# Keys' bias added by TensorE in its PSUM group, keys scaled and rounded from PSUM to int16

### What is the reference?

```python
def _fq_sym(x, axis):
    s = jnp.max(jnp.abs(x), axis=axis, keepdims=True) / 127.0
    s = jnp.maximum(s, 1e-08)
    q = jnp.clip(jnp.round(x / s), -127.0, 127.0) * s
    return x + jax.lax.stop_gradient(q - x)

kv = (cond @ Wkv + bkv).reshape(1, -1, 2, H, hd)     # cond: 2048 tokens x 512, H = 16, hd = 32
k, v = (kv[:, :, 0], kv[:, :, 1])
...
k = _fq_sym(k, axis=-1)                              # one scale per token and head
v = _fq_sym(v, axis=2)
attn = jnp.einsum('bhqd,bhkd->bhqk', q, k)
```

### What does the change do?

The keys' bias is loaded early on three partitions, split by GpSimd into three bf16 rows that add up to it, and added by TensorE as a fifth product of three rows (ones times the rows) that closes the tile's PSUM group. VectorE takes the greatest magnitude from PSUM, multiplies from PSUM by the reciprocal scale into an int16 tile (the conversion rounds), and multiplies that by the scale into the tile `k_work`. The bank is given back by that first multiply (`keys_scaled`). ScalarE no longer copies the context: TensorE reads `cT` itself. The load of `w_p`, which overwrites `cT`'s region, now waits for the last projection of keys instead of the last copy.

```diff
--- before.py
+++ after.py
@@ -61,7 +61,7 @@
         return m.x[:, first:first + tiles, :].rearrange("p t n -> p (t n)")
 
     m.earlier_tile = place(2).rearrange("p (o h k) -> p o h k", o=2, h=2)
-    m.keys_bias = place(3)
+    m.keys_bias, m.keys_ones = place(3).bitcast(BF16)[0:3, 0:D], place(3).bitcast(BF16)[0:3, D:D + P]
     m.w_e, m.w_q = (place(t, NC).rearrange("p (c n) -> p c n", c=NC) for t in (4, 8))
     m.b_p, m.b_f = place(12), place(15)
     m.own_T = m.x[:, 13:13 + NQ, :]
@@ -191,8 +191,9 @@
     m.choice = sb("choice", [P, 4, 2, P])
     m.v_top = sb("v_top", [P, D])
     work = sb("work", [P, 4096])[:]
-    m.ctx_stage, m.k_work = (work[:, at:at + 1024].rearrange("p (u n) -> p u n", u=2) for at in (0, 1024))
+    m.k_work = work[:, 1024:2048].rearrange("p (u n) -> p u n", u=2)
     m.k_work = [m.k_work[:, 0, :], m.k_work[:, 1, :], m.w_e[:, 1, :], m.w_e[:, 2, :]]
+    m.k_int = work[:, 0:512].bitcast(I16).rearrange("p (u n) -> p u n", u=2)
     m.k_parts = work[:, 2048:3584].bitcast(BF16).rearrange("p (u h s d) -> p u h s d", u=2, h=HEADS, s=3)
     m.s_drained = work.rearrange("p (u n) -> p u n", u=2)
     m.k_amax = work[:, 3840:3840 + 6 * HEADS].rearrange("p (u n) -> p u n", u=2)
@@ -207,6 +208,8 @@
     m.values_bias = keys[:, 0:D]
     m.magnitudes = keys[:, D:3 * D].rearrange("p (u n) -> p u n", u=2)
 
+    m.k_bias_given, m.k_bias_rest = keys[0:3, 1536:2048], keys[0:3, 6144:6656]
+    m.k_bias_parts = [keys[0:3, at:at + 256].bitcast(BF16) for at in (6656, 6912, 7168)]
     m.raw, m.quant = (keys[:, at:at + NC * D].rearrange("p (c n) -> p c n", c=NC) for at in (2048, 4096))
     m.keysT = [t.bitcast(BF16).rearrange("p (t h k) -> p t h k", t=NT // 2, h=HEADS)[0:3 * HD] for t in (keys[:], m.region_a[:])]
 
@@ -697,13 +700,13 @@
     choose_step = sem("choose_step")
     choose_pe = sem("choose_pe")
 
-    ctx_staged = sem("ctx_staged")
     keys_done = sem("keys_done")
     values_done = sem("values_done")
-    keys_taken = sem("keys_taken")
+    keys_scaled = sem("keys_scaled")
+    k_bias_loaded = sem("keys_bias_loaded")
+    k_bias_step = sem("keys_bias_step")
     values_taken = sem("values_taken")
     k_scale_step = sem("k_scale_step")
-    k_rounded = sem("k_rounded")
     k_rescaled = sem("k_rescaled")
     k_high = sem("k_high")
     k_rest = sem("k_rest")
@@ -807,6 +810,7 @@
 
     def sync(sp):
         sp.dma_start(m.values_bias, io["L1_xattn_bkv"][D:2 * D].partition_broadcast(P)).then_inc(values_bias_loaded, 16)
+        sp.dma_start(m.k_bias_given, io["L1_xattn_bkv"][0:D].partition_broadcast(3)).then_inc(k_bias_loaded, 16)
         sp.dma_start(m.raw, io["L1_ffn_weight"].rearrange("(c p) n -> p c n", p=P)).then_inc(weight_loaded, 16)
 
 
@@ -815,14 +819,13 @@
         sp.dma_start(m.w_e, io["L0_ffn_expert_w"].rearrange("(c p) n -> p c n", p=P)).then_inc(m.experts_loaded, 16)
         sp.dma_start(m.b_e, io["L0_ffn_expert_b"].unsqueeze(0)).then_inc(m.experts_loaded, 16)
         sp.dma_start(m.earlier_tile, io["earlier_tile"]).then_inc(chain_loaded, 16)
-        sp.dma_start(m.keys_bias, io["L1_xattn_bkv"][0:D].partition_broadcast(P)).then_inc(chain_loaded, 16)
         sp.dma_start(m.b_p, io["L1_xattn_bp"].partition_broadcast(P)).then_inc(query_loaded, 16)
         sp.dma_start(m.b_f, io["L1_ffn_bias"].partition_broadcast(P)).then_inc(query_loaded, 16)
         sp.dma_start(m.w_q, io["L1_xattn_Wq"].rearrange("(c p) n -> p c n", p=P)).then_inc(query_loaded, 16)
         sp.dma_start(m.b_q, io["L1_xattn_bq"].unsqueeze(0)).then_inc(query_loaded, 16)
 
 
-        sp.wait_ge(ctx_staged, 2 * NT)
+        sp.wait_ge(keys_done, NT)
         sp.dma_start(m.w_p, io["L1_xattn_Wp"].rearrange("(c p) n -> p c n", p=P)).then_inc(later_loaded, 16)
 
     def gpsimd(pool, tail):
@@ -834,6 +837,27 @@
             pool.wait_ge(v_rows_ready, 1)
             nc.gpsimd.tensor_tensor(m.values[:, t, :], m.values[:, t, :], m.v_top[:], ALU.mult).then_inc(scaled_there, 1)
 
+        def split_bias(given, rest, parts, loaded, step):
+
+            pool.wait_ge(loaded, 16)
+            nc.gpsimd.tensor_copy(parts[0], given).then_inc(step, 1)
+            pool.wait_ge(step, 1)
+            nc.gpsimd.tensor_tensor(rest, given, parts[0], ALU.subtract).then_inc(step, 1)
+            pool.wait_ge(step, 2)
+            nc.gpsimd.tensor_copy(parts[1], rest).then_inc(step, 1)
+            pool.wait_ge(step, 3)
+            nc.gpsimd.tensor_tensor(rest, rest, parts[1], ALU.subtract).then_inc(step, 1)
+            pool.wait_ge(step, 4)
+            nc.gpsimd.tensor_copy(parts[2], rest).then_inc(step, 1)
+            pool.wait_ge(step, 5)
+
+        def place_bias(rows, ones, parts, step):
+
+            for n in (2, 1, 0):
+                nc.gpsimd.tensor_copy(rows[0:n + 1], parts[n][0:n + 1]).then_inc(step, 1)
+                pool.wait_ge(step, 8 - n)
+            nc.gpsimd.memset(ones, 1.0).then_inc(step, 1)
+
         def split(t):
             k, parts = by_head(m.k_work[t % K_BUFFERS]), m.k_parts[:, t % 2]
 
@@ -848,11 +872,15 @@
             pool.wait_ge(k_high, 2 * t + 2)
             nc.gpsimd.tensor_tensor(parts[:, :, 2, :], k, parts[:, :, 1, :], ALU.subtract).then_inc(k_rest, 1)
 
+        split_bias(m.k_bias_given, m.k_bias_rest, m.k_bias_parts, k_bias_loaded, k_bias_step)
         for b in range(END):
             if b == MIX.stop - 2:
                 deviations(slice(0, EARLY), 2 * EARLY + 2)
             if b == MIX.stop - 1:
                 deviations(slice(EARLY, NT), 2 * NT + 2)
+            if b == SOFTMAX:
+                pool.wait_ge(normed, NT - NQ)
+                place_bias(m.keys_bias, m.keys_ones, m.k_bias_parts, k_bias_step)
             for step in tail.get(b, ()):
                 step()
             if b % 2 == 0 and 0 <= key_turn(b) - 2 < LAST:
@@ -865,18 +893,20 @@
             if n < NT:
                 out, column, done, taken = VALUES, D, values_done, values_taken
             else:
-                out, column, done, taken = KEYS, 0, keys_done, keys_taken
-            if half == 0:
-                pe.wait_ge(ctx_staged, n + 1)
-                if t >= 2:
-
-
-                    pe.wait_ge(taken, t - 1)
+                out, column, done, taken = KEYS, 0, keys_done, keys_scaled
+            if half == 0 and t >= 2:
+
+
+                pe.wait_ge(taken, t - 1)
             for c in (2 * half, 2 * half + 1):
                 for step in steps_at(2 * n + half, c % 2):
                     total(step)
-                last = nc.tensor.matmul(out[:, u, :], m.ctx_stage[:, u, c * P:(c + 1) * P], m.w_kv[:, c, column:column + D],
-                                        start=(c == 0), stop=(c == NC - 1))
+                last = nc.tensor.matmul(out[:, u, :], cT[:, c, t, :], m.w_kv[:, c, column:column + D],
+                                        start=(c == 0), stop=(c == NC - 1 and n < NT))
+            if half and n >= NT:
+                if t == 0:
+                    pe.wait_ge(k_bias_step, 9)
+                last = nc.tensor.matmul(out[:, u, :], m.keys_ones, m.keys_bias, start=False, stop=True)
             if half:
                 last.then_inc(done, 1)
 
@@ -974,7 +1004,7 @@
         def counts():
 
             pe.wait_ge(choose_step, 3)
-            pe.wait_ge(chain_loaded, 32)
+            pe.wait_ge(chain_loaded, 16)
             nc.tensor.matmul(COUNTS, m.same_expert[:], m.count[:, 1:4], start=True, stop=True)
             for half in range(2):
                 for other in range(2):
@@ -1161,18 +1191,10 @@
                 dve.wait_ge(tern, 6)
                 nc.vector.tensor_scalar(m.ternary[:], m.raw, -1.0, None, ALU.max).then_inc(tern, 1)
 
-        def take_keys(t):
-            if t >= K_BUFFERS:
-
-
-                dve.wait_ge(k_rest, 2 * (t - K_BUFFERS) + 2)
+        def scale_keys(t):
+
             dve.wait_ge(keys_done, t + 1)
-            nc.vector.tensor_tensor(m.k_work[t % K_BUFFERS], KEYS[:, t % 2, :], m.keys_bias, ALU.add).then_inc(keys_taken, 1)
-
-        def scale_keys(t):
-
-            dve.wait_ge(keys_taken, t + 1)
-            nc.vector.tensor_reduce(amax[t % 2], by_head(m.k_work[t % K_BUFFERS]), AX.X, ALU.max, apply_absolute_value=True).then_inc(k_scale_step, 1)
+            nc.vector.tensor_reduce(amax[t % 2], by_head(KEYS[:, t % 2, :]), AX.X, ALU.max, apply_absolute_value=True).then_inc(k_scale_step, 1)
             dve.wait_ge(k_scale_step, 3 * t + 1)
             if t >= 2:
 
@@ -1184,13 +1206,15 @@
 
         def round_keys(t):
 
-            k = m.k_work[t % K_BUFFERS]
+            k_int = by_head(m.k_int[:, t % 2, :])
             dve.wait_ge(k_scale_step, 3 * t + 3)
-            nc.vector.tensor_tensor(by_head(k), by_head(k), over_head(k_inv[t % 2]), ALU.mult).then_inc(k_rounded, 1)
-            dve.wait_ge(k_rounded, 2 * t + 1)
-            nc.vector.tensor_scalar(k, k, MAGIC, MAGIC, ALU.add, ALU.subtract).then_inc(k_rounded, 1)
-            dve.wait_ge(k_rounded, 2 * t + 2)
```

(28 more changed lines are left out.)

### What did one profiled run look like?

The page is one execution under the profiler, slowest core; times in us unless marked ns, Lnnn a source line. Parts: engine busy times, 40 slices in busy tenths (PEclk is TensorE's granted clock), DMA queues, the critical chain, the costliest instruction groups (busy, mean ns, idle before and its releaser), DMA issues. The chain is left out here.

```text
span 657.4 us, 8594 instructions; the slowest of 8 cores (646.4 to 657.4 us)
## 1 busy us (share of the span) xinstructions
PE 561.7 (85%) x3222; PEld 380.1 (58%) x3222; DVE 564.1 (86%) x840; ACT 286.3 (44%) x327; POOL 251.0 (38%) x159
## 2 busy tenths in 40 slices
PE   1487599999999999988899988969786599879975
PEld 1363488888888888875477333534343355556552
DVE  1498799999999999997973499999999998999932
ACT  1385232232323223214443122255565298999940
POOL 0258686766757666500110000165556601101100
PEclk9789699999999999997999899998989579999977
DMA  6835333534454453412006000000002000000000
GB/s 169 255 91 144 128 81 83 118 83 111 87 103 97 92 108 82 103 25 80 1 1 193 0 0 1 0 0 1 0 1 65 0 1 2 1 2 1 2 17 16
DMA packets 24045, 38.64 MB, mean 59 GB/s; under 512 B 3554, under 2 KB 8162, under 8 KB 24004
## 3 DMA queue, kind: packets, MB, share of 16 engines
q1 hardware_dynamic: 24004, 38.09, 23.6%
HBM read 37.39 MB, written 0.69 MB: 58 GB/s over the span
## 5 line engine op out<-in xcount | busy, mean ns | idle before, releaser
L512 POOL TENSOR_TENSOR sb_region_c<-sb_region_a,sb_region_b 128x2048 f32<-128x2048 f32 x31 | 116.3, 3753 | 54.2 <-DVE sb_kv_low L610 53.4
L594 PE MATMUL psum<-sb_kv_high,sb_windows_high 128*128 128x512 f32 x320 | 125.9, 393 | 9.0 <-DVE sb_kv_low L610 9.0
L878 PE MATMUL psum<-sb_region_d,sb_work 128*128 128x512 f32 x256 | 126.1, 623 | 6.4 <-DVE sb_work L1170 4.6
L548 ACT CAST sb_kv_high<-sb_region_c 128x2048 fp32r<-128x2048 f32 (+1 forms) x35 | 61.5, 1761 | 159.6 <-PE psum L594 147.6
L594 PE MATMUL psum<-sb_kv_low,sb_windows_high 128*128 128x512 f32 x320 | 125.5, 392 | 0.0
L594 PE MATMUL psum<-sb_kv_high,sb_windows_low 128*128 128x512 f32 x320 | 125.5, 392 | 0.0
L1668 DVE TENSOR_SCALAR_CACHE_REDUCE sb_work<-psum,sb_small 128x1024 f32<-128x1024 f32 x64 | 79.6, 1274 | 1.0 <-ACT sb_region_b L1924 0.6
L610 DVE TENSOR_TENSOR sb_kv_low<-sb_region_c,sb_kv_high 128x1792 fp32r<-128x1792 f32 (+1 forms) x34 | 76.7, 2255 | 2.0 <-ACT sb_kv_high L548 1.9
L878 PEld LDWEIGHTS psum<-sb_region_d,sb_work 128*128 128x128 f32 x256 | 46.0, 196 | 48.7 <-issue 48.5
L594 PEld LDWEIGHTS psum<-sb_kv_high,sb_windows_high 128*128 128x128 f32 x320 | 60.7, 190 | 22.9 <-issue 10.0
L646 DVE TENSOR_TENSOR sb_region_c<-psum,sb_turned_ctx 128x2048 f32<-128x2048 f32 x31 | 71.0, 2292 | 3.1 <-PE psum L594 0.4
(11 more groups left out here) (225 smaller groups left out, 857.6 us busy)
## 6 DMA issues: line engine op xcount, KB each, us to landing
sb_windows_high<-k_parts SPq DMA_DIRECT2D x32, 256.0 KB, 4.0
sb_windows_low<-k_parts SPq DMA_DIRECT2D x32, 256.0 KB, 4.6
sb_x<-x SPq DMA_DIRECT2D x4, 1024.0 KB, 12.7
sb_region_c<-ctx SPq DMA_DIRECT2D x16, 256.0 KB, 7.0
sb_turned_ctx<-ctx_turned SPq DMA_DIRECT2D x32, 128.0 KB, 2.0
sb_region_d<-L_xattn_Wkv SPq DMA_DIRECT2D x1, 2048.0 KB, 7.8
sb_keys<-L_ffn_weight SPq DMA_DIRECT2D x1, 1024.0 KB, 6.6
sb_x<-L_ffn_expert_w SPq DMA_DIRECT2D x1, 1024.0 KB
```

The costliest lines, as they stand in the source:

```text
L512: return engine.tensor_tensor(four(m.kv[:, g % 2, :])[:, cbs], v[:, cbs, g, :].unsqueeze(2).to_broadcast(shape), c[:, cbs, g, :].unsqueeze ...
L548: nc.scalar.copy(m.kv_high[:, u, lo * WIDE:hi * WIDE], m.kv[:, u, lo * WIDE:hi * WIDE]).then_inc(kv_high, 1)
L594: last = nc.tensor.matmul(m.psum[:, NC * u + lc, :], weights, rows[:, u, chunk], start=(mc == 0 and n == 0), stop=(mc == lc and n == len(p ...
L878: last = nc.tensor.matmul(out[:, u, :], m.ctx_stage[:, u, c * P:(c + 1) * P], m.w_kv[:, c, column:column + D], start=(c == 0), stop=(c == ...
```

### How long did it take before?

| | |
|---|---|
| median of 3 runs | 662.19 us (656.8 to 664.02) |
| profiled execution | 659.19 us; span of its slowest core 657.4 us (cores: 646.4 to 657.4) |
| granted TensorE clock, mean of each core | 0.938 to 0.955 |
| TensorE matmul busy | 561.7 us (85%) |
| VectorE busy | 564.1 us (86%) |
| ScalarE busy | 286.3 us (44%) |
| GpSimd busy | 251.0 us (38%) |

### What was predicted before the run?

VectorE bounded the sixteen key tiles; without 20.3 us of its work it needs about 82 us, but TensorE some 87 us, with waits about 89 us, 13 us less. From 662.2 us, with the runs' spread, that gave 648 us, range 641 to 656.

### Did it help?

New time over old: 0.9744, so faster.

The kernel after takes 642.3 us (median of 4 runs, 642.19 to 645.97) against 661.29 us for the kernel before on the same chip (4 runs): ratio 0.9744, 95% interval 0.9697 to 0.9791, or 14 to 20 us less. The forecast was 648 us, with a range of 641 to 656. Among the 26 fast runs of the kernel before that were made beside the experiments, the 14 in which two or more cores had a granted TensorE clock of 0.90 to 0.92 (the others 0.94 to 0.96) took 659.9 to 664.8 us and the other 12 took 655.8 to 659.6 us, median 657.7, while no run of the kernel after had such cores: against those 12 the gain is 15.4 us.

The account below looks back on a forecast made before the run.

Parts of the forecast that it names:

- The cause of the gain: Sixteen key tiles: VectorE bounds them; bias add (5.5 + 5.5 us) and rounding (5.1 + 4.2 us) go, 20.3 us in all.
- The staging copy: Context copy on ScalarE: it leaves ScalarE and is not on the path; no gain counted for it.
- The saved time reaches the end: After the key tiles: attention starts when the last key tile is done, so the 13 us saved reach the end.
- TensorE as the next limit: Key tiles: products 3.60 us, transposes 1.06 us and the bias product make about 5.0 us per tile, 80 us in all.
- The bias product: TensorE's added product in each key tile: estimated at 0.2 to 0.45 us from one projection record.
- The longer hold of a bank: Key tiles: PSUM's two banks are given back only after the multiply, so some waits appear; about 89 us expected.
- The rival by which the kernel would end slower: Key tiles: projection, scaling and transposes run one after the other, 7.4 instead of 6.4 us; kernel about 678 us; slower 0.04.
- The stretch from the first tile's reading to the last one's scaling: Sixteen key tiles: expected to take about 89 us, 13 us less than before.
- TensorE's work: Key tiles' stretch: 80 us for the keys, some 87 us with the queries' products that share it.
- the waits: Key tiles' stretch: with both engines nearly full and banks held until the multiply, some 87 us becomes about 89 us.
- VectorE's remaining work: Key tiles' stretch: magnitude and first multiply stay as long when reading PSUM; VectorE alone would need about 82 us.
- The sum: Whole kernel: from 662.2 us, with the key tiles' stretch 13 us shorter, to 648 us.

### Why was the prediction right, and what was off in it?

**The cause of the gain.** VectorE set the pace of the keys' stretch, and the change took two of its full-tile operations off each of the sixteen tiles: the bias add (11.0 us in all) and the rounding by adding and subtracting a constant (9.3 us). The stretch shrank from 110.4 to 96.0 us (medians of eight cores), which is 14.4 us of the 19 measured between the medians (interval 14 to 20). Each half alone gave about its own size: with the bias on TensorE and the rounding kept, 10.0 us; with the int16 rounding and the bias still on VectorE, 8.3 us, both against a kernel without the staging copy.

**The staging copy.** The prediction put it off the path. That holds: with the copy alone taken out, ScalarE is busy 17.4 us less and the kernel is the same within its interval (0.9941 to 1.0014).

**The saved time reaches the end.** The prediction had the attention start when the last key tile is done. From the first drained scores to the end it is 134.9 us on the slowest core of both profiles, and 134.3 before against 135.1 us after in the median of the eight cores, so at most about 0.8 us was given back.

**TensorE as the next limit.** The prediction expected 20.3 us of VectorE's work to go but only 13 us to reach the end, because TensorE, at about 5.0 us per tile, would come next. This is the step that made it right, and it was shown. Where TensorE is the limit, its bias products follow each other every 4.90 us (start us, duration us):

```profile
480.94 0.38 PE L909 MATMUL psum<-sb_x 3*128 3x512 bf16 x1
...
485.84 0.38 PE L909 MATMUL psum<-sb_x 3*128 3x512 bf16 x1
...
490.74 0.38 PE L909 MATMUL psum<-sb_x 3*128 3x512 bf16 x1
```

VectorE's busy time fell by 20.2 us while the stretch fell by 14.4 us, and the two halves' separate gains add up to 4.2 us more than the whole (18.6 with the copy's 0.3). VectorE now waits for TensorE, 6.7 us in 6 of the 16 tiles, where it had not waited before. A quarter of the keys' projection left out gave 3.2 us in the kernel after, and 0.2 us in the kernel before.

**The bias product.** It was estimated at 0.2 to 0.45 us. Its record is 0.384 us, and the next projection's record starts about 0.32 us after it does.

**The longer hold of a bank.** The rival by which the kernel would end slower, with projection, scaling and transposes one after the other, did not come about. The prediction also expected some waits because a PSUM bank is given back only after the multiply. TensorE's wait for a bank did not grow but fell, from 6.4 us in 5 tiles to 3.3 us in 2 (engine, line waiting, line waited for, us, times, longest; L878 and L904 are the projection, L1170 the bias add and L1211 the multiply that give the bank back). Before:

```profile
PE psum L878 <- DVE sb_work L1170: 4.6, 3, 2.8
...
PE psum L878 <- DVE sb_x L1170: 1.8, 2, 1.4
```

and after:

```profile
PE psum L904 <- DVE sb_work L1211: 3.3, 2, 2.1
```

The four records of the projection behind the longer of the two waits (start us, duration us, in brackets the wait):

```profile
433.94 3.66 PE L904 MATMUL psum<-sb_region_d,sb_region_b 128*128 128x512 f32 x4 [2.05 <-DVE sb_work L1211]
```

They took 3.66 us, where four others take 1.88 to 1.98 us at a granted clock of 1.00. TensorE had been busy without a pause from 409 to 431.9 us, at a granted clock of 1.00; behind the wait it was 0.53, near the lower of TensorE's two levels (1.2 and 2.4 GHz). So this wait was followed by a further loss of about 1.7 us. A third bank for the keys was not tried, so what the two waits cost in the end stays open.

**What was off.** The stretch from the first tile's reading to the last one's scaling was forecast at 89 us and measured 88.6 us, against 101.9 us before: 13.3 us, where 13 had been forecast. That it came so close is in part luck, for two terms were off and cancelled. The windows of the two stretches, before and after (from and to, us, then busy us and records of TensorE, its weight loads, VectorE, ScalarE and GpSimd; TensorE's granted clock, DMA share and GB/s):

```profile
414.10:516.00 101.90, 81.83 (x399) 42.25 (x400) 97.22 (x164) 53.14 (x62) 56.32 (x46) 0.93 0.04 11
...
411.40:500.00 88.60, 82.85 (x406) 41.22 (x407) 77.39 (x130) 45.57 (x48) 57.30 (x45) 0.97 0.03 10
```

TensorE's work was forecast at 87 us, and the waits at 2 us more. TensorE was busy for 82.9 us and idle for 5.75 us: 3.3 us for the bank and 2.5 us, near the end, for GpSimd's split of a late tile. VectorE's remaining work came out as the prediction had it, 19.8 us less busy where 20.3 us were removed, but not because its parts stayed as they were. The first multiply, which had read two tiles from SBUF in 628 to 1424 ns, takes 627 to 692 ns from PSUM; the second, still from SBUF, went the other way, from 0.72 us in the mean to 0.85 us.

The time came out 6 us below the point, at 642.3 us, and this the mechanism does not explain. The medians differ by 19.0 us and the stretch gives 14.4 of them. The sum started from 662.2 us, one median, while the next set of before gave 661.3 us, and the faster 12 of 26 further runs of it have a median of 657.7 us, 15.4 us above the kernel after. What makes the other runs of before slower, in which stretch, and whether the change ends that, no run shows. In the two profiles, 3.0 of the 16.8 us are a difference in when the slowest core reaches the keys, nearly all of it there before the first projection starts; no run ties it to the change.

### What carries over to other kernels?

Count the work that a change takes off the engine that sets a stretch, and then add up the next engine's work for the same stretch, tile by tile, side work included. The larger of the two sums bounds the stretch from below, and where they come close, waits add to it: here VectorE was left with 77 us and TensorE with 83 us, and the stretch took 88.6 us. Before moving an operation to a second engine, see that its own sum leaves room; here 20 us came off one engine, and 14 us came off the stretch. A copy on an engine that nobody waits for was worth nothing by itself here, though its busy time was 17.4 us.

### What did the runs show of the hardware?

VectorE's operations that read a tile from PSUM kept their length beside a busy GpSimd, and multiplies that read two from SBUF did not. In the kernel after, on one core, the form, count and min/median/max ns, with the first and last start:

```profile
L1197 DVE TENSOR_REDUCE sb_work<-psum x16: 677/683/692, 411.4 to 496.1; 128x16 f32<-128x512 f32 x16
L1211 DVE TENSOR_TENSOR sb_work<-psum,sb_work x16: 627/691/692, 414.9 to 497.9; 128x512 int16<-128x512 f32 x16
L1217 DVE TENSOR_TENSOR sb_work<-sb_work x8: 691/692/1762, 415.6 to 488.9; 128x512 f32<-128x512 int16 x8
```

and in the kernel before, on the same core, the multiply and the rounding that the change replaced:

```profile
L1189 DVE TENSOR_TENSOR sb_x<-sb_x,sb_work x8: 628/1000/1424, 425.7 to 507.6; 128x512 f32<-128x512 f32 x8
L1191 DVE TENSOR_SCALAR sb_x<-sb_x x8: 426/427/1262, 427.0 to 508.3; 128x512 f32<-128x512 f32 x8
```

The Trainium skill, page "SBUF — State Buffer", section "Who interferes with whom", has a rule for this: a VectorE instruction with two SBUF inputs contends with a GpSimd instruction that reads SBUF, and one with at most one SBUF input, outside the two-port modes, does not. The traces agree: the multiply with one input in PSUM was never longer than 692 ns, and those with both in SBUF were up to 1424 and 1762 ns long. The rounding reads only one tile from SBUF and was up to 1262 ns long all the same; in which mode it ran no run shows. In the timeline after, the 1.76 us one starts at 461.91 us, just behind a GpSimd operation on SBUF that starts at 461.86 and takes 1.27 us. In the kernel before, on that core, the seven of the sixteen first multiplies that began while GpSimd was at work took 1.30 to 1.42 us and the other nine 0.63 to 0.69 us, while the bias add, with one input in PSUM, ran beside GpSimd in eleven of sixteen tiles and never took over 0.69 us. That this contention, and not something else, makes them long was not tested by a run of its own.

Writing float32 as int16 and reading int16 cost VectorE nothing in the median for a tile of 128x512: 691 ns from PSUM to int16, and 692 ns from int16 to float32, against 693 ns for the second multiply, in float32, before.
